# Sampling of a deformable convolution: two passes of transposes and matmuls per convolution, two PSUM banks per step

**Trace summary.** How to read it: one execution, slowest core, us unless ns; L and a number is a source line. 1 busy time by engine, 2 the same in 40 slices (tenths; PEclk the granted TensorE clock), 3 DMA queues, 4 the chain that set the end, 5 groups by cost and what they waited for, 6 DMA issues and landing times. The chain is left out here.

```text
span 12051.9 us, 337397 instructions
## 1 busy us (share of the span) xinstructions
PE 11074.3 (92%) x133078; PEld 8457.9 (70%) x133078; DVE 9815.6 (81%) x14111; ACT 10353.3 (86%) x10426; POOL 5059.6 (42%) x3633
## 2 busy tenths in 40 slices
PE   6689999999999999999999999850899899999999
PEld 4389999999999999999999984420633455555555
DVE  4578888888888888888888886799878788888888
ACT  3299999999999999999999993596778899998998
POOL 0033333333333433343333430133200588888887
PEclk9899999999999999999999995985999899999999
DMA  6488888888888888888888888444544333333332
GB/s 165 129 223 213 214 218 217 218 214 211 215 214 214 217 216 219 218 219 216 215 216 215 219 205 198 136 163 132 171 150 156 116 101 102 108 101 103 101 101 85
DMA packets 818421, 2128.02 MB, mean 177 GB/s; under 512 B 145699, under 2 KB 414369, under 8 KB 674497
## 3 DMA queue, kind: packets, MB, share of 16 engines
q1 hardware_dynamic: 800912, 2072.13, 64.3%
q10 hardware_dynamic: 15120, 30.71, 0.7%
q0 software_dynamic: 832, 3.59, 0.1%
HBM read 1782.85 MB, written 323.30 MB: 175 GB/s over the span
## 5 line engine op out<-in xcount | busy, mean ns | idle before, releaser
L884 PE MATMUL dc_p<-dc_t 96*64 96x90 f32 (+1 forms) x103896 | 4658.9, 247 | 144.9 <-issue 71.7
L884 PEld LDWEIGHTS dc_p<-dc_t 96*64 96x64 f32 x103896 | 4370.8, 136 | 418.1 <-issue 416.4
L955 POOL TENSOR_TENSOR dc_t<-dc_t 128x324 f32<-128x324 f32 (+1 forms) x2885 | 2591.8, 898 | 4028.3 <-DVEq L1043 2738.2
L1019 DVE TENSOR_TENSOR dc_t<-dc_p,dc_t 128x810 f32<-128x810 f32 (+1 forms) x2886 | 3043.5, 1055 | 896.4 <-DVEq L1016 861.1
L831 ACT ACTIVATE dc_t<-dc_t 96x2304 f32<-96x2304 f32 x1447 | 3189.0, 2204 | 105.6 <-ACTq L830 104.5
L836 ACT ACTIVATE dc_t<-dc_t 96x2304 f32<-96x2304 f32 x1446 | 3049.9, 2109 | 0.0
L2545 DVE TENSOR_TENSOR_SCAN ms_t<-ms_t,ms_p 128x512 f32<-128x512 f32 x1728 | 2127.0, 1270 | 283.7 <-PE ms_p L2487 203.7
L2461 POOL TENSOR_TENSOR ms_t<-ms_t 128x1536 f32<-128x1536 f32 x576 | 1987.9, 3456 | 503.3 <-DVE ms_t L2545 499.6
L2497 PE MATMUL ms_p<-ms_t,top_t 128*128 128x512 f32 x3456 | 1774.7, 596 | 0.0
L925 PE MATMUL dc_p<-dc_t 128*128 128x180 f32 (+1 forms) x7488 | 1536.5, 337 | 3.4 <-issue 2.0
L2487 PEld LDWEIGHTS ms_p<-top_t,ms_t 128*128 128x128 f32 x6912 | 850.9, 141 | 966.4 <-issue 693.8
(11 more groups left out here) (258 smaller groups left out, 9527.7 us busy)
## 6 DMA issues: line engine op xcount, KB each, us to landing
dc_t<-sxd SPq DMA_DIRECT2D x1447, 864.0 KB, 6.1
ms_t<-bcd SPq DMA_DIRECT2D x576, 256.0 KB, 3.3
dc_t<-xrT SPq DMA_DIRECT2D x49, 675.0 KB, 9.7
kvd<-wk_t SPq DMA_DIRECT2D x18, 1536.0 KB, 5.1
szd<-mi_t SPq DMA_DIRECT2D x36, 768.0 KB, 4.4
xvd<-mi_t SPq DMA_DIRECT2D x36, 768.0 KB, 4.8
dld<-mi_t SPq DMA_DIRECT2D x36, 768.0 KB, 3.4
ms_t<-dld SPq DMA_DIRECT2D x36, 768.0 KB, 6.8
```

The source lines that it names most:

```text
L884: ins = e.matmul(PT[j % 2][o:o + 64, t // 3, t % 3 * nr * CG:(t % 3 + 1) * nr * CG], HX[:, m // 2 % RP, m % 2, t * 128 + o:t * 128 + o + 6 ...
L955: e.tensor_tensor(ZH[:, n % 4, :, 0:m], z[:, :, 0:m], z[:, :, nr * CG - m:nr * CG], ALU.add)\
L1019: e.tensor_tensor(Zt[:, n % 4, 0:nr * LEN].rearrange("p (b m i) -> p b m i", b=3, i=CG), PT[n % 2][:, :, 0:3 * nr * CG].rearrange("p b (m ...
```

**Starting point.**

| What | Value |
|---|---|
| median of 3 runs | 12056.17 us (12046.54 to 12099.12) |
| the profiled execution, its span | 12053.83 us, 12051.9 us |
| busy, whole span | PE 92%, ACT 86%, DVE 81%, POOL 42% |
| 3000 to 3500 us, inside the sampling | PE 489.92, ACT 476.02, DVE 409.85, POOL 195.62 us busy |
| the same stretch: PE clock, DMA | 0.99 of full speed, busy share 0.83 |
| the same stretch: pairs of hats made | 110 |
| TensorE sampling matmuls, 90 and 108 columns | 243 and 256 ns each from issue to end, overlapping |
| ScalarE's two operations on a pair of hats | 2205 and 2110 ns |
| idle of PE's weight loads ahead of the sampling matmuls, same stretch | 31.3 us |

**Computes.**

```python
def deform_conv2d(x, offset, weight, bias, pad=PAD):
    ...
    sy = off[:, :, :, 0] + kys[None, None, :, None, None] + hh[None, None, None, :, None]
    sx = off[:, :, :, 1] + kxs[None, None, :, None, None] + ww[None, None, None, None, :]
    y0f = jnp.floor(sy)
    x0f = jnp.floor(sx)
    dy = sy - y0f
    dx = sx - x0f
    ...
    val = gather(y0, x0, (1 - dy) * (1 - dx)) + gather(y0, x0 + 1, (1 - dy) * dx) \
        + gather(y0 + 1, x0, dy * (1 - dx)) + gather(y0 + 1, x0 + 1, dy * dx)
    patches = val.reshape(Bx, C, KK, Hx, Wx)
    out = jnp.einsum('bikhw,oik->bohw', patches, weight.reshape(Cout, Cin, KK))
    return out + bias[None, :, None, None]
...
f_w = deform_conv2d(xr, off_w, w_dcnw, b_dcnw)
f_h = deform_conv2d(xr, off_h, w_dcnh, b_dcnh)
```

**Patch.** TensorE now works through a convolution in two passes, (4 steps, 5 blocks) and (6 steps, 8 blocks), in place of five of 2 steps each. Sampling runs 10 steps ahead of the transposes, in place of 6. A step's results lie in two PSUM banks, in place of three: 50 units of 18 columns for a tile of 5 rows (45 are used, the rest is cleared once), 54 for a tile of 6 rows, where tap 4 is split into two matmuls per half. The two convolutions' results get a bank each, and the transposes two. A pair of hats is handed back during the sampling of the pair behind it, in place of at the convolution's matmul. The row weights are made on VectorE, with two operations per half tile (set the sign bit, then add 1 and take the maximum with 0), in place of ScalarE.

```diff
...
-    RP, AHEAD, LEAD = 8, 12, 6
+    RP, AHEAD, LEAD = 8, 12, 10
     EXTRA = AHEAD // 2 + 1
     LEN = TAPS * CG
-    NPR = NG // 2
-    pieces = [range(2 * LEN * g // 128, 2 * LEN * (g + 1) // 128) for g in range(NPR - 1)]
-    pieces.append(range(2 * LEN * (NPR - 1) // 128, NCK))
+    passes = [(0, 4, range(5)), (4, 6, range(5, NCK))]
...
-        VA = p.sb([128, 2, NG * LEN])
-        VT = p.sb([128, 2, 3, 128])
+        VA = p.sb([128, 2, NCK * 128])
+        VT = p.sb([128, 8, 128])
         ACC = p.sb([128, 3, 2, CM])
         FT = p.sb([HM, 2, 4, 128])
         QX = p.sb([W, 1])
-        PT = [p.ps([128, 3, 512]) for _ in range(2)]
-        PR = p.ps([128, 512])
-        PF = p.ps([128, 512])
+        PT = [p.ps([128, 2, 512]) for _ in range(2)]
+        PR = p.ps([128, 2, 512])
+        PF = p.ps([128, 2, 512])
...
+        def spread(nr):
+            if nr == 5:
+                return [(t, 0, 5, t // 5, t % 5 * 5) for t in range(TAPS)]
+            return [(t, 0, 6, 0, 6 * t) for t in range(4)] + [(4, 0, 3, 0, 24), (4, 3, 3, 1, 0)] + \
+                [(t, 0, 6, 1, 6 * t - 27) for t in range(5, TAPS)]
...
-                        sum_load(i, 2 + b * NT + y)
                         for q in range(10):
                             pair_load((10 * i + q) % RP, b, y, q)
                             if q == 0 and i % 3 == 0:
                                 chunk_load(i, b, e.snap(near * (4 * (y // 3) + PADT - 6) + w * STEP + 3))
-                            if q == 3:
+                            if q == 4:
+                                sum_load(i, 2 + b * NT + y)
+                            if q == 9:
                                 done = b * NT + y if i >= 2 else e.snap(((w + 31) >> 5) * NRB + (b * NT + y))
                                 store_tile(i, done, s_st[i % 2])
                                 sum_store((i - 2) % 3, done)
...
-                def row_weights(i, step):
-
-                    o = slice(step // 2 * HM * ROWSOF[i % 3], (step // 2 + 1) * HM * ROWSOF[i % 3])
-                    if step % 2 == 0:
...
-                    row_weights(0, step)
...
-                            row_weights((i + 1) % NRB, (4, 5, 9, 10).index(j))
+                    for n in range(0, NBB, 2):
+                        distance((n + AHEAD) // 2 + 1)
+                        hats((n + AHEAD) // 2)
...
-                def sample(m):
...
-                    for t in range(TAPS):
+                    for t, r, count, bank, at in spread(nr):
                         for h in range(2):
-                            o, first = 64 * h, BASES[i % 3][h] + t // 3
-                            ins = e.matmul(PT[j % 2][o:o + 64, t // 3, t % 3 * nr * CG:(t % 3 + 1) * nr * CG],
+                            o, first = 64 * h, BASES[i % 3][h] + t // 3 + r
+                            ins = e.matmul(PT[j % 2][o:o + 64, bank, at * CG:(at + count) * CG],
                                            HX[:, m // 2 % RP, m % 2, t * 128 + o:t * 128 + o + 64],
-                                           XW[:, i // 3 % 2, first:first + nr, g * CG:(g + 1) * CG],
+                                           XW[:, i // 3 % 2, first:first + count, g * CG:(g + 1) * CG],
                                            start=True, stop=True, tile_position=(0, o))
+                            if t == 0 and h == 1 and freed:
+                                ins.then_inc(s_free, 1)
                     ins.then_inc(s_t, 1)
...
+                e.wait_ge(s_ps, 2).then_inc(s_ps, -2)
                 for m in range(2):
                     sample(m)
                 for m in range(2, LEAD):
                     e.wait_ge(s_pt, 1).then_inc(s_pt, -1)
-                    if m % 2:
-                        e.sem_inc(s_free, 1)
-                    sample(m)
+                    sample(m, m % 2 == 0)
+                e.wait_ge(s_pt, 2)
+                e.sem_inc(s_free, 1)
                 e.wait_ge(s_w, 16).then_inc(s_w, -16)
...
+                    for n in range(0, NBB, NG):
+                        i, conv = n // NB, n // NG % 2
+                        for first, count, blocks in passes:
+                            e.wait_ge(s_va, count).then_inc(s_va, -count)
+                            for u, c in enumerate(blocks):
+                                ins = e.transpose(PR[:, u // 4, u % 4 * 128:(u % 4 + 1) * 128],
+                                                  VA[:, conv, 128 * c:128 * (c + 1)], k.ident[:, :])
+                            if first == 0:
+                                ins = turn_sum((i - 1) % NRB, conv)
+                            ins.then_inc(s_tr, 1)
+                            for m in range(n + first + LEAD, n + first + LEAD + count):
+                                e.wait_ge(s_pt, 1).then_inc(s_pt, -1)
+                                sample(m % NBB, m % 2 == 0 and m > n + first + LEAD)
+                            e.wait_ge(s_vt, 1).then_inc(s_vt, -1)
+                            if first == 0:
+                                e.wait_ge(s_ff, 1).then_inc(s_ff, -1)
+                            for u, c in enumerate(blocks):
+                                o = min(128, NG * LEN - 128 * c)
+                                ins = e.matmul(PF[:, conv, 0:CM], VT[0:o, u, :], WD[0:o, c, conv, :],
+                                               start=(c == 0), stop=(c == NCK - 1), skip_group_check=True)
+                                if u == 0:
+                                    ins.then_inc(s_free, 1)
+                        ins.then_inc(s_f, 1)
...
                     for n in range(NBB):
-                        halve(n + 5)
-
-                for n in range(5):
+                        halve(n + 9)
+
+                for n in range(9):
                     halve(n)
...
+                for q in range(2):
+                    e.memset(PT[q][:, 1, 360:512], 0.0).then_inc(s_ps, 1)
...
-                    o, nr = slice(s * (CM // 4), (s + 1) * (CM // 4)), ROWSOF[i % 3]
+                    o, nr = slice(s * HM, (s + 1) * HM), ROWSOF[i % 3]
                     e.tensor_tensor(V[:, 0:CM * nr].rearrange("p (c r) -> p c r", r=nr)[:, o, :],
-                                    OYT[:, i % 2, o].unsqueeze(2).to_broadcast([128, CM // 4, nr]),
-                                    TAB[:, i % 2, 0:nr].unsqueeze(1).to_broadcast([128, CM // 4, nr]), ALU.add)\
+                                    OYT[:, i % 2, o].unsqueeze(2).to_broadcast([128, HM, nr]),
+                                    TAB[:, i % 2, 0:nr].unsqueeze(1).to_broadcast([128, HM, nr]), ALU.add)\
                         .then_inc(s_rw, 1)
+
+                def row_weights(i, step):
+
+                    nr = ROWSOF[i % 3]
+                    o = slice(step // 2 * HM * nr, (step // 2 + 1) * HM * nr)
+                    if step == 0:
+                        e.wait_ge(s_hyf, 1).then_inc(s_hyf, -1)
+                    if step % 2 == 0:
+                        e.wait_ge(s_rw, 1).then_inc(s_rw, -1)
+                        e.tensor_scalar(V[:, o].bitcast(U32), V[:, o].bitcast(U32), 0x80000000, None, ALU.bitwise_or)\
+                            .then_inc(s_va2, 1)
+                    else:
+                        e.wait_ge(s_va2, 1).then_inc(s_va2, -1)
+                        e.tensor_scalar(HY[:, i % 2, o], V[:, o], 1.0, 0.0, ALU.add, ALU.max).then_inc(s_hy, 1)
 
...
-                def unload(n):
+                def unload(i, conv, first, blocks):
                     e.wait_ge(s_tr, 1).then_inc(s_tr, -1)
-                    g = n % NG // 2
-                    if g == 2:
-                        keep_sum((n - 14) // NB % 2, n // NG % 2 ^ 1)
...
+                    if first == 0:
+                        keep_sum((i - 1) % 2, conv)
+                    e.tensor_copy(VT[:, 0:len(blocks), :].rearrange("p u x -> p (u x)"),
+                                  PR[:, :, :].rearrange("p k x -> p (k x)")[:, 0:len(blocks) * 128]).then_inc(s_vt, 1)
...
-                    if j % NG == 0:
-                        e.wait_ge(s_hy, 1).then_inc(s_hy, -1)
+                    if j == 0:
+                        e.wait_ge(s_hy, 2).then_inc(s_hy, -2)
                     e.wait_ge(s_t, 1).then_inc(s_t, -1)
                     nr = depth(n)
-                    hy = HY[:, i, j * 9 * nr:(j + 1) * 9 * nr]
+                    m = 25 if nr == 5 else 27
+                    hy = HY[:, i, j * 9 * nr:j * 9 * nr + 2 * m]
                     e.tensor_tensor(
-                        Zt[:, n % 4, 0:nr * LEN].rearrange("p (b m i) -> p b m i", b=3, i=CG),
-                        PT[n % 2][:, :, 0:3 * nr * CG].rearrange("p b (m i) -> p b m i", i=CG),
-                        hy.rearrange("p (b m) -> p b m", b=3).unsqueeze(3).to_broadcast([128, 3, 3 * nr, CG]),
+                        Zt[:, n % 4, 0:2 * m * CG].rearrange("p (b m i) -> p b m i", b=2, i=CG),
+                        PT[n % 2][:, :, 0:m * CG].rearrange("p b (m i) -> p b m i", i=CG),
```

(101 more changed lines are left out.)

**Estimate beforehand.** The prediction took TensorE to bound the sampling. It called the sum of its terms (+50 us in five-row tiles net of saved switches, +100 and -58 us in six-row tiles) near zero, slightly up: 12080 us, range 11950 to 12240.

**Outcome.** New time over old: 1.0131, so slower.

The changed kernel takes 12238.61 us (median of 4 runs, 12216.63 to 12253.5), the kernel before 12076.92 us (median of 4, 12046.54 to 12099.12). The ratio is 1.0131, 95% interval 1.0113 to 1.0148: slower by 1.3%, some 160 us. The profiled execution took 12234.02 us, its span 12232.2 us.

A forecast was written before the change was run, and what follows sets the result against it.

The forecast's parts named there:

- -58 us in six-row tiles: TensorE's saved switches between sampling and full-width work in six-row tiles, claimed to offset half of the split tap: -58 us.
- VectorE's 3.9 us per pair: VectorE's load after gaining row weights and more elements and losing some copies: about 3.9 of 4.5 us per pair.
- TensorE bounds the sampling: TensorE, busy 489.92 of 500 us, was said to limit the sampling, ahead of ScalarE (476.02) and VectorE (409.85).
- Three of five switches saved: On TensorE, fewer switches between sampling and full-width work: about 0.2 us each, 0.6 us per convolution, -170 us over 288.
- The split tap: On TensorE in six-row tiles, extra narrow matmuls and their weight loads: 0.2 us per pair, +100 us over 480 pairs.
- ScalarE stays just behind TensorE: ScalarE loses the row weights, but its hats alone were said to need 4.32 us per pair.
- The bursts: TensorE and VectorE waiting on each other: 0.5 to 1 us per five-row tile net of saved switches, about +50 us.
- The way to the other side: VectorE's backlog clears during convolution matmuls, so bursts cost nothing and TensorE sets the pace: 11985 us; chance of faster 0.29.

**Why the prediction was right in its range and wrong in its size.**

The main cause: the two-pass order makes TensorE sample 4 and 6 steps in a row with only two PSUM tiles to fill. A tile's round trip (1.30 us of weight loads, 0.48 us for the last matmul and until VectorE starts, 1.10 us multiplication, 0.40 us until TensorE loads again) is 3.28 us, two steps of sampling only 2.74 us, so in five-row tiles TensorE stands still for about half a microsecond at each boundary between pairs inside a burst, three times per convolution. These boundaries hold 1.59 of the 2.27 us of waiting in the bursts of such a convolution. With five passes of two steps and all else of the change in place, the kernel took 12060.78 us in place of 12238.61, a ratio to the kernel before of 0.9999 (0.9987 to 1.0011). With the multiplication halved in every step (about half of the taps left out, 0.93 us less per pair) it took 11976.17 us; with 0.63 us per pair taken from VectorE outside the round trip, by cutting two additions, and VectorE about as busy as in that run (352 against 349 us of 500), it took 12231.55 us.

The prediction gave 12080 us as the likeliest time, 11950 to 12240 us as the range, and "same" (0.36) just ahead of "slower" (0.35). The kernel before took 12056.17 us by the three runs that it started from, 12076.92 us with the fourth. The changed kernel's 12238.61 us is slower by 1.3% and lies 1.4 us inside the range, which is luck: one of the four runs took 12253.5 us, and even at 1 us per five-row tile the prediction's terms reach only some 12190 us. Two of its sums do not come out either. Its terms, +50 us in five-row tiles with the saved switches counted in, and +100 and -58 us in six-row tiles, add up to +92 us, about 12150 us, and not to 12080. And VectorE's 3.9 us per pair should be 4.0 (409.85 us by 110 pairs is 3.73 us, and 0.2 + 0.19 - 0.1 us come on top). Point by point:

- *TensorE bounds the sampling, by its busy time.* Right for the kernel before. After the change no engine was the bound in a burst: TensorE, VectorE and the hand-over took turns.
- *Three of five switches saved, 0.2 us each, 0.6 us per convolution, -170 us.* Right in sign, too small. From the last sampling weight load to the first of the next burst, five passes take 7.86 us per convolution of a five-row tile, two take 6.59: 1.27 us saved (1.49 us against the kernel before). The 0.2 us gap ahead of the sampling was only a part of a switch.
- *The split tap costs 0.2 us per pair in six-row tiles, +100 us.* Too large. A pair of 72 weight loads takes 3.21 us in the kernel before where nothing disturbs it, one of 80 takes 3.30 us with five passes (medians from the first load to the last): 0.10 us, over 480 pairs 46 us.
- *ScalarE stays just behind TensorE.* It got room (445.83 us busy in place of 476.02), and it sets the pace in neither kernel: the hats of a pair were finished at least 8 us before their sampling in the kernel before, at least 12.5 us in the changed one. Whether the room bought anything is not separated: the five-pass kernel has it too, pays for the split tap, and takes the time of the kernel before.
- *The bursts: "With only two PSUM tiles TensorE then waits for VectorE", 0.5 to 1 us per five-row tile net, +50 us.* This is the step that failed, in size and partly in reason. With the 0.6 us of saved switches put back, it priced the waiting at 0.85 to 1.1 us per five-row convolution, and at nothing in six-row tiles. Against five passes the bursts cost 2.12 us per five-row convolution and 1.56 us per six-row one. The saved switches were too small as well, and the two errors cancel in part: net of them, the two-pass order costs 0.85 us per five-row convolution, 1.7 us per tile, 163 us over 96 tiles, and 0.21 us per six-row convolution, 20 us in all. Against the kernel before, the whole change costs 0.51 us and 0.69 us per convolution, 98 and 66 us, where the prediction had +50 and +42 us. I had added up VectorE's work in a burst (3.2 us per pair, as much as the sampling) and took the wait for a shortage of that work, worst in the half tile with the row weights. But the row weights matter less: cut to 2 of 90 columns, they gave back 58 to 76 us (12162.3 us). And the additions that I counted in hardly matter: with both cut, the kernel was 7 us faster. What I left out are the 0.88 us between fill, use and next fill in each trip (0.24 us of them the step's last matmul). I also took a pair of sampling as 3.20 us; in the bursts without waits, its weight loads need 2.74 us, so that there was less to hide the trip behind than I thought.

The way to the other side that the prediction named, that the backlog is worked off during the convolution's matmuls, could not come about: what was missing was no backlog, and a latency inside the burst can't be caught up later.

The Trainium skill, page Perfetto Trace Analysis, section Optimization Strategy, says that the same gap repeating on the engine that should be saturated can mean that SBUF or PSUM does not suffice for the next tile, by the number of buffers or their size. The trace agrees: the gap has a median of 0.58, 0.58 and 0.55 us at the three places in a five-row convolution. The Trainium skill, page Perfetto Trace Analysis, section Matmuls, wants independent groups of matmuls to rotate through PSUM banks so that emptying one overlaps the next. Here they do rotate, and the overlap is not complete: two fills take 2.74 us, the round trip 3.28 us.

A third PSUM tile for the samples, which by this account would let the bursts run at full pace, was not tried: three tiles of two banks, two banks for the transposes and two for the results are ten banks, and the kernel's PSUM tiles take eight now. Nor was a shorter hand-back tried, from VectorE to TensorE without GpSimd in between.

**What to carry to other kernels.**

Before merging many small phases of an engine into few long ones, look at what the short phases in between were hiding. With two buffers, add up fill, hand-over, use and hand-back of one buffer from the timeline; if that is longer than two fills, a long burst runs at the pace of the round trip. Then what shortens the trip helps most: 0.93 us per pair taken from VectorE inside the trip gave 262 us, 0.63 us outside it gave 7 us. And shorten it for every buffer, since the wait moves to the one that was left: with the trip of one of the two tiles shortened, 0.47 us per pair gave 92 us.

**What the runs showed that I had not expected.**

- The hand-overs cost more than half of the multiplication's 1.10 us: 0.48 us from the last weight load of a step to VectorE's start, 0.24 us of it the last matmul, and 0.40 us from VectorE's end to TensorE's next weight load, by way of GpSimd and two semaphore waits of TensorE.
- A matmul of 108 columns split into two of 54 costs 0.10 us per pair of steps, for eight more instructions (four more matmuls): less than I put on it.
- Halving a multiplication from 900 to 450 elements took its time from 1090 to 625 ns, not to half.
